# Recurrence with its steps in one written-out order, and the rounding remainder taken by VectorE in place of GpSimd

### What does this kernel compute?

```python
    def _lstm_last(Wih, Whh, bih, bhh, xs):
        def step(carry, x_t):
            h, c = carry
            g = x_t @ Wih.T + h @ Whh.T + bias
            i, f, gg, o = jnp.split(g, 4, axis=-1)
            c = jax.nn.sigmoid(f) * c + jax.nn.sigmoid(i) * jnp.tanh(gg)
            h = jax.nn.sigmoid(o) * jnp.tanh(c)
            return ((h, c), None)
        ...
    for p in range(1, MAX_SKIP + 1):
        nw = Tv // p
        wins = h[:, :nw * p, :].reshape(Bv * nw, p, Hd)
        last = _lstm_last(Wih[p - 1], Whh[p - 1], bih[p - 1], bhh[p - 1], wins)
        idx = jnp.arange(nw) * p + (p - 1)
        h = h.at[:, idx, :].set(last.reshape(Bv, nw, Hd))
# second layer, whose start is also touched: three products of node mixing and weights
    h = jnp.einsum('bjf,kfo->kbjo', x, W)
    out = einsum(adj_0, h[0]) + einsum(adj_1, h[1]) + einsum(adj_2, h[2])
```

### Which lines change?

- The recurrence's 72 tile steps are written out in one list, in another order; the loop and its turn ends are gone, and each wait of TensorE for a bank names the very gate that read the bank last.
- VectorE subtracts the remainder itself, right behind its rounding; GpSimd has no instruction of the recurrence any more.
- At the start of the second layer, the seven LSTM weight parts are turned earlier, the first tile's product moves one turn earlier, and the second tile is rounded, subtracted and mixed in halves.

```diff
-            pOut, pPick, pTurn = BANK[0:2], BANK[2], BANK[3:8] + BANK[6:8]
-            AT_ONCE = 3
+            pOut, pPick, pTurn = BANK[0:2], BANK[2], BANK[3:8] + BANK[3:5]
+            AT_ONCE = 4
...
                 def turn_others(t, s, j, at):
-                    if t < 3:
-                        for part in ((3,), (4, 5), (6,))[t]:
+                    if t < 2:
+                        for part in ((4,), (5, 6))[t]:
                             turn_weights(part)
...
-                for part in range(AT_ONCE - 1):
+                for part in range(2):
                     take(part)
                 act.wait_ge(var_done, 1)
                 act.activation(aff2[:, 0:1], mv2[:, 1:2], ACT.Sqrt, bias=eps[:, 0:1]).then_inc(root_done, 1)
-                take(AT_ONCE - 1)
+                take(2)
 
                 def take_before(t, s, j, at):
                     if t == 0:
                         take(3)
+                        take(4)
 
                 def take_after(t, s, j, at):
                     if t == 0:
-                        take(4)
-                    if t == 1:
                         take(5)
                         take(6)
...
                 def low(t, s, j, at):
                     if t == 0:
                         return
+                    if t == 1:
+                        for q, (ready, done) in enumerate(((first_hi, first_lo), (hi_done, lo_done))):
+                            half = slice(2 * q, 2 * q + 2)
+                            pool.wait_ge(ready, 2)
+                            pool.tensor_tensor(x1_lo[:, s, half, :], x1[:, s, half, :], x1_hi[:, s, half, :].bitcast(F32),
+                                               ALU.subtract).then_inc(done, 1)
+                        return
                     pool.wait_ge(hi_done, t + 1)
...
                 def mix(t, s, j, at):
-                    if t:
+                    if t == 1:
+                        pe.wait_ge(first_lo, 2)
+                        mix_rows(t, s, range(2))
+                        pe.wait_ge(lo_done, 2)
+                        mix_rows(t, s, range(2, TB))
+                    elif t:
                         pe.wait_ge(lo_done, t + 1)
...
+                def first_product(t, s, j, at):
+                    if t == 0:
+                        pe.wait_ge(w_in, 16 * 5)
+                        product_rows(t, s)
+
                 def product(t, s, j, at):
+                    if t:
+                        product_rows(t, s)
+
+                def product_rows(t, s):
                     if late(t):
                         pe.wait_ge(z1_done, t - 1)
-                    elif t == 0:
-                        pe.wait_ge(w_in, 16 * 5)
-                        pe.wait_ge(weights_sb, 6)
-                    if t == 1:
-                        pe.wait_ge(weights_sb, 7)
                     for b in range(TB):
                         pe.wait_ge(mixed_done, TB * t + b + 1)
                         for k in range(3):
                             ins = pe.matmul(pO[s][:, P * b:P * b + P], mixed[:, s, k, b, :], W3s[:, k, :], start=(k == 0), stop=(k == 2))
                     ins.then_inc(prod_done, 1)
-                return [(4, product), (3, mix), (2, first_mix), (0, turn)]
+                return [(4, product), (3, first_product), (3, mix), (2, first_mix), (0, turn)]
...
                 def high(t, s, j, at):
                     if t == 0:
                         return
+                    if t == 1:
+                        act.wait_ge(x1_done, TB + 2)
+                        act.copy(x1_hi[:, s, 0:2, :], x1[:, s, 0:2, :]).then_inc(first_hi, 1)
+                        act.wait_ge(x1_done, TB + TB)
+                        act.copy(x1_hi[:, s, 2:TB, :], x1[:, s, 2:TB, :]).then_inc(hi_done, 1)
+                        return
...
+                def first_mixed(t, s, j, at):
+                    if t == 0:
+                        mixed_rows(t, s)
+
                 def copy_mixed(t, s, j, at):
+                    if t:
+                        mixed_rows(t, s)
+
+                def mixed_rows(t, s):
...
-            HEAD = [(0, k, 0, 0) for k in range(4)]
-            LOOP_TURNS = 3
-            LOOP = [(1, 0, 0, 2), (0, 4, 0, 4), (1, 1, 0, 2), (0, 5, 0, 4), (1, 0, 1, 2), (0, 6, 0, 4), (1, 1, 1, 2), (0, 7, 0, 4)]
-            REST = [(pi, k, step, 0) for pi, k, step in (
-                (1, 6, 0), (2, 0, 0), (1, 7, 0), (2, 1, 0), (1, 6, 1), (2, 0, 1), (2, 2, 0), (1, 7, 1),
-                (2, 1, 1), (2, 3, 0), (2, 0, 2), (2, 2, 1), (2, 1, 2), (2, 4, 0), (2, 3, 1), (2, 2, 2),
-                (2, 5, 0), (2, 4, 1), (2, 3, 2), (3, 0, 0), (2, 5, 1), (2, 4, 2), (2, 6, 0), (3, 0, 1),
-                (2, 5, 2), (2, 7, 0), (2, 6, 1), (3, 0, 2), (3, 1, 0), (2, 7, 1), (2, 6, 2), (3, 1, 1),
-                (2, 7, 2), (3, 2, 0), (3, 1, 2), (3, 3, 0), (3, 2, 1), (3, 0, 3), (3, 3, 1), (3, 2, 2),
-                (3, 1, 3), (3, 3, 2), (3, 2, 3), (3, 3, 3))]
-            PLAN = [(1, HEAD), (LOOP_TURNS, LOOP), (1, REST)]
-            N_STEPS = len(HEAD) + LOOP_TURNS * len(LOOP) + len(REST)
+            ORDER = [
+                (0, 0, 0), (0, 1, 0), (0, 2, 0), (0, 3, 0), (0, 11, 0), (1, 0, 0), (0, 6, 0), (1, 1, 0),
+                (0, 10, 0), (0, 5, 0), (1, 0, 1), (0, 7, 0), (1, 5, 0), (0, 9, 0), (1, 1, 1), (0, 8, 0),
+                (1, 3, 0), (0, 4, 0), (1, 5, 1), (1, 4, 0), (2, 0, 0), (1, 3, 1), (1, 2, 0), (2, 1, 0),
+                (1, 4, 1), (0, 12, 0), (0, 15, 0), (2, 0, 1), (1, 2, 1), (0, 13, 0), (2, 4, 0), (2, 0, 2),
+                (2, 1, 1), (0, 14, 0), (2, 2, 0), (2, 4, 1), (2, 1, 2), (1, 6, 0), (2, 2, 1), (1, 7, 0),
+                (2, 3, 0), (2, 4, 2), (1, 6, 1), (2, 5, 0), (1, 7, 1), (2, 3, 1), (2, 6, 0), (3, 0, 0),
+                (2, 5, 1), (2, 3, 2), (2, 2, 2), (3, 0, 1), (2, 5, 2), (2, 7, 0), (2, 6, 1), (3, 0, 2),
+                (3, 1, 0), (2, 7, 1), (2, 6, 2), (3, 1, 1), (2, 7, 2), (3, 2, 0), (3, 1, 2), (3, 3, 0),
+                (3, 2, 1), (3, 0, 3), (3, 3, 1), (3, 2, 2), (3, 1, 3), (3, 3, 2), (3, 2, 3), (3, 3, 3)]
+            N_STEPS = len(ORDER)
             TAIL = N_STEPS - LAST_STEPS
             ONE_SET = TAIL + 1
 
 
-            PLACE = {(pi, k): 2 * pi + k % 2 for part in (HEAD, LOOP) for pi, k, _, _ in part}
-            free = [4, 5, 0, 2, 1, 3]
-            for pi, k, step, _ in REST:
+            PLACE, free = {}, list(range(PLACES))
+            for pi, k, step in ORDER:
                 if step == 0:
                     PLACE[pi, k] = free.pop(0)
...
+            STEPS, BANK_READ, reads = [], {}, {}
+            for n in range(N_STEPS):
+                ts = TileStep(n, STEPS[-1].g + len(STEPS[-1].gates) if n else 0, STEPS[-1].l + (STEPS[-1].step > 0) if n else 0)
+                STEPS.append(ts)
+                for q, g in enumerate(ts.gates):
+                    bank = ts.slot if n < ONE_SET else 1, g
+                    BANK_READ[n, g] = reads.get(bank, 0)
+                    reads[bank] = ts.g + q + 1
+
+            def over(visit):
+
+                for n in range(TAIL):
+                    visit(STEPS[n], STEPS[n - 1] if n else None)
+                return STEPS[TAIL - 1:]
 
...
-            def on_pool(pool):
-                def visit(ts, prev):
-                    pool.wait_ge(hi_done, ts.n + 1)
-                    h = cols(G[:, ts.slot, O, :], ts)
-                    if ts.ends:
-                        pool.tensor_tensor(ts.windows(H_lo), h.rearrange("p (w b) -> p w b", b=GB),
-                                           ts.windows(H_hi).bitcast(F32), ALU.subtract).then_inc(lo_done, 1)
-                    else:
-                        pool.tensor_tensor(cols(S_lo[:, ts.place, :], ts), h, cols(S_hi[:, ts.place, :], ts).bitcast(F32), ALU.subtract).then_inc(lo_done, 1)
-                return [(1, in_tail(visit, over(pool, visit, lambda ts: None)))]
-
             def on_pe(pe):
                 def visit(ts, prev):
-                    if isinstance(ts.n, int) and ts.n == 0:
+                    if ts.n == 0:
                         pe.wait_ge(lw_split, PARTS)
                     if ts.pi == 0:
-                        pe.wait_ge(h_low_done, GT if isinstance(ts.n, int) and ts.n < len(HEAD) else NT)
-                    if ts.needs is not None:
+                        pe.wait_ge(h_low_done, GT if ts.n < GT else NT)
+                    if ts.needs:
                         pe.wait_ge(lo_done, ts.needs)
-                    for j, g in enumerate(ts.gates):
-                        if isinstance(ts.n, int) and ts.n >= ONE_SET:
-                            pe.wait_ge(gate_sb, ts.g - (len(ts.gates) - 1 - j))
-                        elif not ts.fresh:
-
-
-                            pe.wait_ge(gate_sb, ts.g - (len(prev.gates) if prev else 3) - (len(ts.gates) - 1 - j))
+                    for g in ts.gates:
+                        if BANK_READ[ts.n, g]:
+                            pe.wait_ge(gate_sb, BANK_READ[ts.n, g])
```

(39 more changed lines are left out.)

### What did one profiled run look like?

How to read it: one execution, slowest core, us unless ns; L and a number is a source line. 1 busy time by engine, 2 the same in 40 slices (tenths; PEclk the granted TensorE clock), 3 DMA queues, 4 the chain that set the end, 5 groups by cost and what they waited for, 6 DMA issues and landing times.

```text
span 646.2 us, 11623 instructions
## 1 busy us (share of the span) xinstructions
PE 604.8 (94%) x3806; PEld 521.7 (81%) x3806; DVE 517.2 (80%) x1371; ACT 475.0 (74%) x869; POOL 258.0 (40%) x330
## 2 busy tenths in 40 slices
PE   7999969999999989898989999999997899999994
PEld 6884469999989967676779999887776787778894
DVE  4997868888678857877878888877798997858995
ACT  3888768888764577778777786766578899756765
POOL 3225329989580014434442333333465675300000
PEclk9999989999999999989999999999998999999998
DMA  5443011210000000000000000000000000001222
GB/s 147 132 125 83 1 49 51 59 56 18 2 2 1 1 1 2 1 0 0 0 0 1 2 2 1 0 2 2 0 0 2 3 6 14 4 6 58 66 66 82
DMA packets 32782, 16.90 MB, mean 26 GB/s; under 512 B 1964, under 2 KB 32728, under 8 KB 32728
## 3 DMA queue, kind: packets, MB, share of 16 engines
q1 hardware_dynamic: 31672, 15.69, 8.3%
q10 hardware_dynamic: 1056, 0.52, 0.3%
HBM read 11.76 MB, written 4.46 MB: 25 GB/s over the span
## 4 chain that ended last, share of the span: by engine, by line
PE 73%; DVE 13%; ACT 6%; issue 4%; POOL 1%; SPq 1%; DMA 1%; DVEq 0%; ACTq 0%; POOLq 0%
PE banks L1334 27%; PE banks L951 7%; PE banks L741 4%; PE banks L1644 3%; DVE G L1383 3%; PE banks L608 3%; PE banks L1112 2%; PE banks L1657 2%; PE banks L1102 2%; PE banks L1515 2%; PE banks L1526 2%; DVE S_c L1405 2%; PE banks L1084 2%; PE banks L936 2%; PE banks L937 2%
## 5 line engine op out<-in xcount | busy, mean ns | idle before, releaser
L1344 ACT ACTIVATE G<-banks,lstm_b 128x512 f32<-128x512 f32 (+1 forms) x252 | 154.7, 635 | 56.2 <-PE banks L1334 46.3
L1334 PE MATMUL banks<-T_hi,WT_hi 128*128 128x512 f32 (+2 forms) x252 | 96.3, 382 | 12.4 <-POOL T_lo L1306 10.1
L1306 POOL TENSOR_TENSOR T_lo<-G,T_hi 128x512 f32 (+2 forms) x36 | 49.2, 1366 | 116.9 <-DVE T_hi L1386 116.9
L1334 PE MATMUL banks<-T_hi,WT_lo 128*128 128x512 f32 (+2 forms) x252 | 95.4, 379 | 0.0
L1334 PE MATMUL banks<-T_lo,WT_hi 128*128 128x512 f32 (+2 forms) x252 | 95.4, 378 | 0.0
L1309 POOL TENSOR_TENSOR S_lo<-G,S_hi 128x512 fp32r<-128x512 f32 (+1 forms) x36 | 45.5, 1264 | 75.2 <-DVE S_hi L1388 75.2
L1334 PEld LDWEIGHTS banks<-T_hi,WT_hi 128*128 128x128 f32 x252 | 48.2, 191 | 22.5 <-issue 9.0
L1383 DVE TENSOR_TENSOR G<-G 128x512 f32<-128x512 f32 (+1 forms) x72 | 47.2, 655 | 15.1 <-ACT G L1350 14.3
L120 DVE BATCH_NORM_STATS2 n_st<-z 128x6 f32<-128x128 f32 x256 | 55.9, 282 | 2.2
L1334 PEld LDWEIGHTS banks<-T_hi,WT_lo 128*128 128x128 f32 x252 | 48.4, 192 | 8.6
L1334 PEld LDWEIGHTS banks<-T_lo,WT_hi 128*128 128x128 f32 x252 | 48.3, 192 | 7.6
(11 more groups left out here) (245 smaller groups left out, 1592.8 us busy)
## 6 DMA issues: line engine op xcount, KB each, us to landing
xs_c<-in_x_dram SPq DMA_DIRECT2D x16, 256.0 KB, 2.7
out_dram<-os_ SPq DMA_DIRECT2D x16, 256.0 KB, 2.3
xs_a<-in_x_dram SPq DMA_DIRECT2D x14, 256.0 KB, 2.8
Wn<-in_L_gnn_Wih_dram SPq DMA_DIRECT2D x4, 256.0 KB, 3.6
score_rows<-sT SPq DMA_DIRECT2D x64, 4.0 KB
Wn<-in_L_gnn_Whh_dram SPq DMA_DIRECT2D x3, 256.0 KB, 5.0
xs_a<-in_x_dram ACTq DMA_DIRECT2D x2, 256.0 KB, 3.8
eT<-score_rows SPq DMA_DIRECT2D x2, 128.0 KB, 1.9
```

Source lines behind the costliest of these rows:

```text
L1306: pool.tensor_tensor(ts.windows(H_lo), h.rearrange("p (w b) -> p w b", b=GB), ts.windows(H_hi).bitcast(F32), ALU.subtract).then_inc(lo_don ...
L1334: ins = pe.matmul(cols(ts.banks[g], ts), w, h, start=(i == 0), stop=(i == len(parts) - 1))
L1344: act.activation(cols(G[:, ts.slot, g, :], ts), cols(ts.banks[g], ts), ACT.Tanh if g == G_ else ACT.Sigmoid, bias=lstm_b[:, 4 * ts.pi + g: ...
```

### What were the times without the change?

| | before |
|---|---|
| time, median of 3 runs | 648.96 us (648.95 to 652.49) |
| profiled execution, its own time | 647.98 us |
| its span | 646.2 us |
| PE / PEld busy | 604.8 / 521.7 us |
| DVE busy | 517.2 us |
| ACT busy | 475.0 us |
| POOL busy | 258.0 us |
| mean granted clock | 0.985 |

### Faster or slower?

Change in run time: -2.4%.

The changed kernel takes 633.66 us (median of 4 runs, 632.14 to 635.84) against 648.96 us before: a ratio of 0.9757, 95% interval 0.9719 to 0.9794, so 15.3 us less. The profiled executions span 630.3 and 646.2 us, 15.9 us apart.

| stage, us | before | after | difference |
|---|---|---|---|
| start of the program to the first layer's last product | 78.5 | 78.1 | -0.4 |
| from there to the recurrence's first matmul (second layer's start, graph layers) | 151.2 | 149.8 | -1.4 |
| recurrence up to its last 126 matmuls | 228.5 | 215.6 | -12.9 |
| the last 126 | 35.6 | 32.4 | -3.2 |
| last matmul to the next layer's third projection | 10.7 | 12.5 | +1.8 |

The account below looks back on a forecast made before the run. The prediction took TensorE to bound most of the recurrence. Gains in head and loop, tail, and second layer's start gave 649 - 11.5 - 1.5 - 1 = 635 us, 8 times in 10 between 627 and 643 us.

Parts of the forecast that it names:

- the three gains of the forecast: Recurrence's head and loop 11.5 us, its five tail steps 1.5 us, second layer's start 1 us, taken from 649 us.
- TensorE bounds the recurrence, and only its head and loop have room: Recurrence: from 328.08 us on, 134.5 us of unbroken matmuls, number and widths unchanged; only head and loop can shorten.
- The room: Recurrence's head and loop, 28 tile steps: 342 matmuls need 80 us of 98.4 us; 18 us are waits and lower clock.
- Of this 11 to 12 us come back: Head and loop: VectorE's 78 us nearly equal TensorE's 80, so only 11 to 12 of the 18 us return.
- GpSimd's work beside it is what makes VectorE's additions long: Loop: VectorE's cell addition takes 1.61 us against 0.69 us elsewhere; GpSimd's work beside it was taken as the reason.
- At each turn's end the last step is finished alone: Loop: last step then handed to GpSimd, 1.54 us per remainder; without turn's end and with VectorE's 0.7 us, it shrinks.
- The new order mixes short first steps with longer ones: Loop: short first steps are packed closely, one of three sources of waits; the new order mixes them; no separate size.
- Tail 1.5 us, second layer's start 1 us: Five tail steps gain about 1.5 us from a shorter remainder; second layer's start perhaps 1 us from the earlier product.
- The other side: Recurrence: VectorE stays slow without GpSimd, 72 subtractions cost 45 us, VectorE limits, about 665 us; slower by over 1%: 0.04.

### Why was the prediction right, and where its steps were not?

The prediction was 635 us (627 to 643); the time is 633.66 us, 15.3 us less than before, where 14 us less was forecast. The main cause is that TensorE no longer waits for the remainder: its direct waits for it in the recurrence fell from 12.4 us to 1.1 us. With the waits went a lower clock that stood behind them. The granted clock was 0.97 in the first 98.4 us of the recurrence, which makes about 3 us (an estimate, 0.03 of 98.4), and 0.95 in its last 126 matmuls; in the changed kernel it is 1.00 in both.

Two changes did this. With the subtraction moved to VectorE alone, loop and order kept, the kernel took 641.2 us, 8.1 us less than before. With the new list and the new start alone, GpSimd still subtracting, it took 642.7 us, 6.5 us less. The sum is 14.6 us, and both together gave 15.3; that they fit so closely is in part chance. Behind the next layer's third projection, where no work of the change lies, the profiled executions of these two kernels took 143.4 and 145.0 us at granted clocks of 0.97 and 0.96, against 141.8 and 141.9 us at 0.98 before and with the whole change. Up to that projection the two had gained 9.1 and 8.4 us, and the whole change 16.0, so there the two gains overlap by 1.5 us. Both take away some of the same waits: TensorE's waits in the recurrence fell from 12.4 to 5.2 us with the one and to 7.1 us with the other.

The hit is in part luck as well: the three gains of the forecast, 11.5, 1.5 and 1 us, came out at 12.9, 3.2 and 1.4 us, 3.5 us more together, and 1.8 us that were not foreseen were lost behind the recurrence.

- *TensorE bounds the recurrence, and only its head and loop have room.* Right. In the changed kernel TensorE is busy for 215.04 of the 215.57 us ahead of the recurrence's last 126 matmuls.
- *The room: 98.4 us for 342 matmuls of 80 us, so 18 us of waits.* The size was a little too large. The matmul behind the 342nd starts at 321.5 us; 18 more, 9 of 512 and 9 of 336 columns, ran ahead of 328.1. At 0.233 us from start to start for 512 columns and 0.157 us for 336, the 606 and 456 matmuls ahead of the last 126 need 213 us, so that this whole stretch of 228.5 us held 15.5 us of waits and low clock; 10.1 us of it are direct waits for the remainder and about 3 us the clock.
- *Of this 11 to 12 us come back, since VectorE's 78 us are as long as TensorE's 80.* 12.9 us came back, and only 2.6 us are left. The estimate of VectorE's load was right: with loop and order kept and VectorE subtracting, it was busy for 76.0 us in head and loop, and ahead of the last 126 matmuls, where 65 subtractions came on top, its busy time went from 181.2 to 179.4 us. But it did not become the limit: with loop and order kept head and loop took 91.0 us, so that it was idle for 15.0 of them, and in the changed kernel it is busy for 179.4 of 215.6 us. What I held back for it was not needed.
- *GpSimd's work beside it is what makes VectorE's additions long.* Right, and shown both ways. With GpSimd's subtraction the cell additions of 512 columns take 1.28 to 1.32 us in either order, without it 0.74 us in either order. And with useless subtractions of the same width put on GpSimd in the changed kernel, where nothing waits for them, the time rose to 671.5 us, with VectorE's busy time at 234.7 us in place of 179.4. While one of the two engines works on two tiles in SBUF, the other's operation of that kind is held. Of VectorE's two-operand operations of 512 columns ahead of the last 126 matmuls, 29 took over 1 us in the kernel before, and every one of them ended 0.55 us behind the end of a GpSimd subtraction, however early it had been started; in the three kernels in which GpSimd had no work there, none took over 1 us. GpSimd's useless subtraction, begun 0.05 us behind one of VectorE's, took 1.80 us; a remainder that GpSimd began with VectorE idle took 1.29 us. The Trainium skill's page "SBUF — State Buffer" says so in "Who interferes with whom": a VectorE instruction with two SBUF inputs contends with a GpSimd instruction that reads SBUF; and in "SBUF: two separate sides", that whichever starts first has the shared ports for its whole instruction. These traces agree.
- *At each turn's end the last step is finished alone; without a turn's end the handover shrinks.* This step failed. Written out in the old order, with no turn ends, each wait for a bank naming its own gate, and VectorE subtracting, the recurrence took 221.2 us up to its last 126 matmuls, and 220.9 us with the loop and the same engine, at granted clocks of 1.00 and 0.99: taking the turn ends away gave nothing. TensorE still waited five times for a remainder there, 6.0 us in all: once right behind the head, and at the third step behind the end of the head and of each former turn. In the kernel before, too, three of its five waits ahead of the last 126 matmuls, 6.2 of 10.1 us, stood at such a third step. The order is the reason: this step is the first on a window of two time steps and needs the tile that was the last of the turn before, with only two short steps between them, and the gates, the cell and the remainder are not done in that time. With GpSimd subtracting, the old order was not tried without the loop, so what the turn ends cost there stays open.
- *The new order mixes short first steps with longer ones.* Right, and worth more than I gave it: with VectorE subtracting, the order alone brings the stretch from 221.2 to 215.6 us, 5.6 us, both at a granted clock of 1.00.
- *Tail 1.5 us, second layer's start 1 us.* The right sign, both too small. The last 126 matmuls take 32.4 us in place of 35.6. TensorE's wait for a remainder in them fell from 2.3 to 0.6 us, 1.7 us, near what was forecast; the other 1.5 us are the clock, which behind the longer wait had matmuls start 0.42 us apart in place of 0.24 (granted clock 0.95, now 1.00). That is the engine alone: 35.6 us with GpSimd subtracting, in the old list and in the new, and 32.4 us with VectorE subtracting, in either order; with useless subtractions put on GpSimd it was 33.5 us. From the first layer's last product to the recurrence, the four kernels with the new start took 149.6 to 149.8 us and the two with the old one 151.1 and 151.2, so 1.4 us; the start was not undone by itself.
- *Not foreseen: 1.8 us are given back behind the recurrence.* TensorE now ends ahead of the other engines. Before, ScalarE's last gate ended 1.2 us behind TensorE's last matmul of the recurrence (493.76 us); now the last gates end 2.5 us behind it (475.91 us), behind a table load that ends at 476.00:

```profile
494.26 0.69 ACT L1344 ACTIVATE G<-banks,lstm_b 128x512 f32<-128x512 f32 x1 [0.81 <-PE banks L1334]
```
```profile
474.72 1.28 ACT L1331 ACT_TABLE_LOAD   x1
...
476.01 2.42 ACT L1331 ACTIVATE G<-banks,lstm_b 128x512 f32<-128x512 f32 x4
```

  The first fence is the kernel before, the second the changed one. The next layer's second projection then starts 6.35 us behind the recurrence's last matmul in place of 5.30, 1.0 us later, with the clock still full. TensorE waits 3.66 us ahead of it in place of 2.61, the granted clock is 0.72 from it to the third projection, where it was 1.00, and the third starts 6.15 us behind the second in place of 5.38, 0.8 us more. The loss goes with the engine: this stretch took 10.7 us with GpSimd subtracting, in the old list and in the new, and 12.5 to 12.8 us with VectorE subtracting and GpSimd free of the recurrence. That the table load is its cause is read from the traces and was not tried.
- *The other side: VectorE's operations stay slow, and the time becomes about 665 us.* It did not come about, because the slow operations had GpSimd as their cause. The kernel in which GpSimd kept working beside VectorE's subtractions came out in that region, 671.5 us, but with GpSimd's work as the cause, which is not the case that this price was for.

What stays open is how the 8.1 us of the engine divide between the shorter remainder (0.69 in place of 1.44 us) and the shorter operations around it (additions of 0.74 in place of 1.32 us); both came together in every kernel in which VectorE subtracts and GpSimd is free. The new start and the exact waits for banks were not undone by themselves either.

### What carries over to other kernels?

Moving an elementwise operation from GpSimd to a busy VectorE can cost VectorE nothing, when GpSimd's instruction was holding VectorE's up: look for one VectorE group whose mean is well over that of the same shape elsewhere (1.32 against 0.69 us) and see in the timeline whether it ends just behind a GpSimd instruction. Writing out a loop gained nothing here (221.2 against 220.9 us), since the stall near its turn's end was a dependence a few steps back; putting independent steps between producer and consumer gained 5.6 us. And a stretch at a lower clock can stand behind a wait, so that a shorter wait is worth more than its own length (3.2 us for a wait that became 1.7 us shorter).

### What did the runs show of the hardware?

The time in which a VectorE instruction is held by GpSimd counts as its own busy time: 1.60 us for an addition of 0.69 us. The busy share of an engine therefore overstates its load when another holds it; with useless work on GpSimd, VectorE's busy time for the same 324 instructions ahead of the last 126 matmuls was 234.7 us in place of 179.4. A rounding copy was held too: one of 0.43 us took 1.30 us in the trace before, while GpSimd subtracted. ScalarE is not touched by it: a gate of 512 columns took 0.685 us beside the useless work on GpSimd and 0.687 us in the changed kernel.

```profile
297.86 1.58 POOL L1306 TENSOR_TENSOR T_lo<-G,T_hi 128x512 f32 x1 [2.70 <-DVE T_hi L1386]
298.42 1.30 DVE L1386 CAST T_hi<-G 128x512 f32 x1
```
